# A Mamba-style mixer on eight cores: in-projection, convolution, SiLU and x projection ordered by halves of the tokens

## The diff under test

The loops over chunks become loops over halves, and over chunks within a half. Units of the first half go to the four banks `bank`, those of the second half to the four banks `rot`. The taps and the SiLU act on 512 columns at a time instead of 1024, so there are 24 tap instructions instead of 12 and 8 SiLU instructions instead of 4. `project_x` runs eight times with half the matmuls. GpSimd still waits for the last tap before it splits the next weights.

```diff
--- before.py
+++ after.py
@@ -266,7 +266,7 @@
         psO, psK = psOK[:, 0:HALF], psOK[:, HALF:]
         bank = [psS[0][:, 0:HALF], psS[0][:, HALF:SK], psS[1][:, 0:HALF], psS[1][:, HALF:SK]]
         rot = [psO, psK, psT[0][:, :], psT[1][:, :]]
-        xc_bank = [*bank, *rot]
+        xc_bank = (bank, rot)
         rot_of_tile = {2: 0, 3: 1, 5: 2, 6: 3}
         out_bank = [b[:, 0:D] for b in (bank[0], bank[1], rot[0], rot[1], bank[2], rot[2], rot[3], bank[3])]
 
@@ -666,7 +666,7 @@
                 pool.tensor_copy(hs2[:, :, k, H * k:H * k + H], hsel).then_inc(c3_ready, 1)
             pool.memset(reg_big[0:REG, :], BIG).then_inc(c3_ready, 1)
 
-            pool.wait_ge(conv_step, (TAPS - 1) * EC)
+            pool.wait_ge(conv_step, 2 * (TAPS - 1) * EC)
             pool.wait_ge(wqkv_in, 16)
             split_weight(wqkvh, wqkvl, wqkv_s, w3_split, NC)
 
@@ -828,19 +828,19 @@
             act.preload_act_table(ACT.Silu)
             act.wait_ge(pad_ready, 1)
 
-            def conv_input(c):
-
-                for n in range(2):
-                    act.wait_ge(xc_mm, 2 * c + n + 1)
-                    act.activation(CV[:, c, HALF * n:HALF * n + HALF], xc_bank[2 * c + n], ACT.Identity,
-                                   bias=vec[:, V_CB + c:V_CB + c + 1],
-                                   scale=vec[:, V_CW + TAPS * c + TAPS - 1:V_CW + TAPS * (c + 1)]).then_inc(tap_last, 1)
-                    act.copy(XCP[:, c, 8 * n:8 * n + 8, TAPS - 1:],
-                             xc_bank[2 * c + n].rearrange("p (b s) -> p b s", b=8)).then_inc(xc_ready, 1)
-
-            def conv_silu(c):
-                act.wait_ge(conv_step, (TAPS - 1) * (c + 1))
-                act.activation(XCS[:, c, :], CV[:, c, :], ACT.Silu).then_inc(xcs_ready, 1)
+            def conv_input(n, c):
+
+                act.wait_ge(xc_mm, EC * n + c + 1)
+                act.activation(CV[:, c, HALF * n:HALF * n + HALF], xc_bank[n][c], ACT.Identity,
+                               bias=vec[:, V_CB + c:V_CB + c + 1],
+                               scale=vec[:, V_CW + TAPS * c + TAPS - 1:V_CW + TAPS * (c + 1)]).then_inc(tap_last, 1)
+                act.copy(XCP[:, c, 8 * n:8 * n + 8, TAPS - 1:],
+                         xc_bank[n][c].rearrange("p (b s) -> p b s", b=8)).then_inc(xc_ready, 1)
+
+            def conv_silu(n, c):
+                cols = slice(HALF * n, HALF * n + HALF)
+                act.wait_ge(conv_step, (TAPS - 1) * (EC * n + c + 1))
+                act.activation(XCS[:, c, cols], CV[:, c, cols], ACT.Silu).then_inc(xcs_ready, 1)
 
             def z_silu(u):
 
@@ -848,18 +848,26 @@
                 act.wait_ge(z_mm, u + 1)
                 act.activation(Z[:, c, HALF * n:HALF * n + HALF], rot[c], ACT.Silu).then_inc(z_ready, 1)
 
-            conv_input(0)
-            conv_input(1)
-            conv_silu(0)
-            conv_input(2)
-            conv_silu(1)
-            conv_input(3)
+            conv_input(0, 0)
+            conv_input(0, 1)
+            conv_input(0, 2)
+            conv_silu(0, 0)
+            conv_input(0, 3)
+            conv_silu(0, 1)
+            conv_input(1, 0)
+            conv_silu(0, 2)
+            conv_input(1, 1)
+            conv_silu(0, 3)
+            conv_input(1, 2)
+            conv_input(1, 3)
+            conv_silu(1, 0)
             z_silu(0)
-            conv_silu(2)
             z_silu(1)
+            conv_silu(1, 1)
             z_silu(2)
+            conv_silu(1, 2)
             z_silu(3)
-            conv_silu(3)
+            conv_silu(1, 3)
 
 
             act.preload_act_table_set("natural_log_exp_and_others")
@@ -1286,15 +1294,17 @@
             dve.tensor_copy(hsel32[:, :].rearrange("p (c h) -> p c h", c=2 * NC),
                             blk.unsqueeze(1).broadcast_to([P, 2 * NC, HC])).then_inc(qg_step, 1)
 
-            for c in range(EC):
-                dve.wait_ge(tap_last, 2 * (c + 1))
-                dve.wait_ge(xc_ready, 2 * (c + 1))
-                cv = CV[:, c, :].rearrange("p (b s) -> p b s", b=B)
-                for k in range(TAPS - 1):
-                    w = vec[:, V_CW + TAPS * c + k:V_CW + TAPS * c + k + 1]
-                    if k > 0:
-                        dve.wait_ge(conv_step, (TAPS - 1) * c + k)
-                    dve.scalar_tensor_tensor(cv, XCP[:, c, :, k:k + S], w, cv, ALU.mult, ALU.add).then_inc(conv_step, 1)
+            for n in range(2):
+                for c in range(EC):
+                    dve.wait_ge(tap_last, EC * n + c + 1)
+                    dve.wait_ge(xc_ready, EC * n + c + 1)
+                    cv = CV[:, c, HALF * n:HALF * n + HALF].rearrange("p (b s) -> p b s", b=B // 2)
+                    for k in range(TAPS - 1):
+                        w = vec[:, V_CW + TAPS * c + k:V_CW + TAPS * c + k + 1]
+                        if k > 0:
+                            dve.wait_ge(conv_step, (TAPS - 1) * (EC * n + c) + k)
+                        dve.scalar_tensor_tensor(cv, XCP[:, c, B // 2 * n:B // 2 * n + B // 2, k:k + S], w, cv, ALU.mult, ALU.add
+                                                 ).then_inc(conv_step, 1)
             dve.wait_ge(aexp_ready, 1)
             dve.tensor_scalar(a_neg[:, :], a_exp[:, :], -1.0, None, ALU.mult).then_inc(a_ready, 1)
             dve.wait_ge(abs_ready, 1)
@@ -1316,7 +1326,7 @@
             dve.wait_ge(ssm_step, 6)
             dve.tensor_tensor(hC, hs, x_C, ALU.mult).then_inc(ssm_step, 1)
 
-            dve.wait_ge(xcs_ready, EC)
+            dve.wait_ge(xcs_ready, 2 * EC)
             for n in range(2):
                 cols = slice(HALF * n, HALF * n + HALF)
                 dve.wait_ge(y_mm, n + 1)
@@ -1773,32 +1783,41 @@
                     pe.wait_ge(z_ready, c + 1)
                 project_in(rot[c], E_IN + P * c, n, z_mm)
 
-            def project_x(c):
-
-                pe.wait_ge(xcs_ready, c + 1)
+            def project_x(n, c):
+
+                pe.wait_ge(xc_ready, EC)
+                pe.wait_ge(xcs_ready, EC * n + c + 1)
                 for ps, q in ((x_delta, 0), (x_B, 1), (x_C, 2)) + (((x_first, None),) if c == 0 else ()):
-                    for g in range(G):
+                    for g in (2 * n, 2 * n + 1):
                         w = ident[:, 0:GR] if q is None else wx_s[:, c, GR * q:GR * q + GR]
                         mm = pe.matmul(ps[GR * g:GR * g + GR, :], w, XCS[:, c, GT * g:GT * g + GT],
                                        start=(c == 0 or q is None), stop=(q is None or c == EC - 1))
-                    if c == EC - 1:
+                    if n == 1 and c == EC - 1:
                         mm.then_inc(dbl_mm, 1)
 
-            for u in range(2 * EC):
-                if u == 3:
-
-                    pe.wait_ge(qg_std, 1)
-                project_in(xc_bank[u], P * (u // 2), u % 2, xc_mm, 2 * (u + 1) if u < 2 else None)
+            for n in range(2):
+                for c in range(EC):
+                    if n == 0 and c == 3:
+
+                        pe.wait_ge(qg_std, 1)
+                    if n == 1 and c == 0:
+
+                        pe.wait_ge(xnl_ready, 4)
+                    project_in(xc_bank[n][c], P * c, n, xc_mm, 2 * (n + 1) if c == 0 else None)
             pe.wait_ge(wx_ready, 4)
-            project_x(0)
+            project_x(0, 0)
+            project_x(0, 1)
             z_unit(0)
-            project_x(1)
+            project_x(0, 2)
             z_unit(1)
+            project_x(0, 3)
             z_unit(2)
-            project_x(2)
+            project_x(1, 0)
             z_unit(3)
+            project_x(1, 1)
             z_unit(4)
-            project_x(3)
+            project_x(1, 2)
+            project_x(1, 3)
             z_unit(5)
             z_unit(6)
```

## What the kernel has to compute

```python
def mixer(x, W_in, conv_w, conv_b, W_x, A_log, D, W_out):   # applied to layernorm(x), x is (16, 64, 256)
    xz = jnp.einsum('bld,ed->ble', x, W_in)
    xc, z = jnp.split(xz, 2, axis=-1)                        # 512 channels each
    xc = silu(causal_depthwise_conv(xc, conv_w) + conv_b)    # 4 taps along the 64 tokens of a batch
    x_dbl = jnp.einsum('ble,fe->blf', xc, W_x)
    delta = jax.nn.softplus(x_dbl[..., :1])
    Bm = x_dbl[..., 1:17]
    C = x_dbl[..., 17:]
    dA = jnp.exp(delta * -jnp.exp(A_log))
    dBx = delta * Bm * xc[..., :16]
    h_t = dA_t * h_(t-1) + dBx_t                             # scan along the tokens
    y = jnp.sum(h * C, axis=-1)[..., None] + xc * D
    return jnp.einsum('ble,de->bld', y * silu(z), W_out)

x = x + cross_attention(layernorm(x), ctx, mask)
x = x + mixer(layernorm(x))
x = x + masked_self_attention(layernorm(x))
```

## The kernel as it stood

| | before |
|---|---|
| median of 3 runs | 249.47 us (249.31 to 250.01) |
| the profiled execution | 248.64 us; span of its slowest core 246.8 us |
| PE busy in the span | 219.7 us (89%) |
| DVE busy | 183.0 us (74%) |
| ACT busy | 158.2 us (64%) |
| POOL busy | 103.8 us (42%) |
| stretch of the change | about 163.5 to 193 us of the span |

### One profiled run, no edit

How to read it: one execution, slowest core, us unless ns; L and a number is a source line. 1 busy time by engine, 2 the same in 40 slices (tenths; PEclk the granted TensorE clock), 3 DMA queues, 4 the chain that set the end, 5 groups by cost and what they waited for, 6 DMA issues and landing times.

```text
span 246.8 us, 5814 instructions; the slowest of 8 cores (244.5 to 246.8 us)
## 1 busy us (share of the span) xinstructions
PE 219.7 (89%) x2121; PEld 173.6 (70%) x2121; DVE 183.0 (74%) x621; ACT 158.2 (64%) x431; POOL 103.8 (42%) x151
## 2 busy tenths in 40 slices
PE   0596999899999999999999997199999898999984
PEld 0345687788888888888887885198666687776962
DVE  4259758887888989999899885276982799833932
ACT  3153559798888889888889862067956611375220
POOL 0051319898698638978643103200016142070210
PEclk9997999999999999999999999869999999999995
DMA  6999443026130362211000001300000000000000
GB/s 127 269 279 301 169 105 88 0 85 160 60 88 1 103 197 68 66 64 56 14 1 3 4 0 22 118 3 1 0 3 0 0 0 1 3 0 3 0 3 21
DMA packets 7875, 15.33 MB, mean 62 GB/s; under 512 B 1440, under 2 KB 4768, under 8 KB 7840
## 3 DMA queue, kind: packets, MB, share of 16 engines
q1 hardware_dynamic: 7840, 14.89, 21.3%
HBM read 14.75 MB, written 0.13 MB: 60 GB/s over the span
## 4 chain that ended last, share of the span: by engine, by line
PE 62%; DVE 16%; ACT 7%; issue 5%; POOL 4%; DMA 4%; SPq 1%; POOLq 0%; DVEq 0%
PE psT L1562 10%; PE psOK L1501 9%; PE psOK L1509 8%; PE psOK L1576 7%; PE psS L1546 5%; PE psS L1759 4%; DMA arena<-wk 4%; PE psOK L1759 2%; PE psT L1759 2%; PE psOK L1584 2%; DVE arena L1324 2%; PE psOK L1597 2%; DVE stat L938 2%; PE psS L1782 2%; DVE arena L950 2%
## 5 line engine op out<-in xcount | busy, mean ns | idle before, releaser
L747 ACT ACTIVATE arena<-arena 128x256 f32<-128x256 f32 x112 | 55.6, 503 | 0.7 <-DVE arena L1046 0.7
L1046 DVE CUSTOM_DVE_ANT_0 arena<-psS,arena 128x256 f32<-128x256 f32 x128 | 46.5, 420 | 4.0 <-issue 4.0
L532 POOL TENSOR_TENSOR cl<-arena,ch 128x256 fp32r<-128x256 f32 x32 | 24.9, 810 | 36.7 <-DVE ch L992 36.7
L755 ACT COPY arena<-psT 128x512 f32<-128x512 f32 x64 | 33.8, 580 | 2.4 <-PE psT L1562 2.4
L1562 PE MATMUL psT<-cst,arena 128*128 128x128 f32 x256 | 33.3, 273 | 0.5 <-ACT arena L755 0.5
L1562 PEld LDWEIGHTS psT<-cst,arena 128*128 128x128 f32 x256 | 29.2, 140 | 3.1 <-ACT arena L755 0.8
L1478 PE MATMUL psT<-cst,arena 128*128 128x128 f32 x32 | 6.5, 355 | 17.3 <-DVE arena L950 9.4
L747 ACT ACTIVATION_READ_ACCUMULATOR arena<-arena 128x1 f32 x112 | 21.8, 194 | 0.0
L595 POOL TENSOR_TENSOR arena<-arena,cst 128x256 f32<-128x256 f32 x16 | 9.8, 614 | 28.1 <-DVE arena L1052 27.9
L1576 PE MATMUL psOK<-arena 128*32 128x128 f32 x512 | 20.6, 279 | 0.0
L1509 PE MATMUL psOK<-wvh,ch 128*128 128x256 f32 x64 | 19.8, 310 | 0.0
(11 more groups left out here) (250 smaller groups left out, 571.5 us busy)
## 6 DMA issues: line engine op xcount, KB each, us to landing
arena<-ctx_tail SPq DMA_DIRECT2D x8, 512.0 KB, 4.2
win_then_head<-mask_head SPq DMA_DIRECT2D x8, 384.0 KB, 4.2
arena<-mask_tail SPq DMA_DIRECT2D x8, 256.0 KB, 6.6
X<-x SPq DMA_DIRECT2D x4, 256.0 KB, 5.5
win_then_head<-winT SPq DMA_DIRECT2D x1, 1024.0 KB, 12.8
arena<-wqkv SPq DMA_DIRECT2D x1, 768.0 KB, 4.5
late_weights<-woutT SPq DMA_DIRECT2D x1, 512.0 KB, 14.1
arena<-wq SPq DMA_DIRECT2D x1, 256.0 KB, 7.1
```

Source lines behind the costliest of these rows:

```text
L532: low_part = pool.tensor_tensor(cl[h][:, c, cols], ctx_t[h][:, c, cols], ch[h][:, c, cols].bitcast(F32), ALU.subtract)
L747: act.activation(SM[g % 2][:, k, :], SM[g % 2][:, k, :], ACT.Exp, bias=least(g, k), scale=-1.0, accum_out=sums[:, g % 4, k:k + 1]).then_in ...
L755: act.copy(PT[g % 2][:, 2 * h:2 * h + 2].rearrange("p k t q -> p (k t q)"), psT[h][:, :]).then_inc(pt_ready, 1)
L1046: dve.tensor_tensor_reduce(SM[g % 2][:, k, :], ps_s[k][:, TAIL * (g % 2):TAIL * (g % 2) + TAIL], msk_b[s % 2][:, TAIL * j:TAIL * j + TAIL] ...
```

## Timing with the edit

The kernel now needs 2.5% more time.

The changed kernel is slower. Its ratio to the kernel before is 1.0247, with a 95% interval of 1.0183 to 1.0311. Two of its four executions, 269.25 and 280.25 us, had cores at a lower granted clock and are left out; the two others took 255.05 and 255.40 us, 5.7 us above the 249.5 us of the kernel before. The profiled execution took 255.40 us, with a span of 253.6 us on its slowest core.

The account below looks back on a forecast made before the run. The prediction took TensorE, then ScalarE, as the bound before; ScalarE's 0.9 us gain would leave TensorE holding softplus, delta's input at 187.71 + 0.75 + 0.4 = 188.9, delivered about 189.2 against 189.4 us: gain 0.2, 249.3 us (248.5 to 250.2).

Parts of the forecast that it names:

- half of a projection costs half, 0.75 us: Last x projection on TensorE: half of it, 0.75 us, comes ahead of the rest; last half starts at 188.9 us.
- The slower side: Late taps, GpSimd's weight split moved into the softplus chain, less dense half projections: together about +1 us, 250.5 us; chance 0.18.
- ScalarE's table would load about 0.9 us sooner: ScalarE before softplus: about 0.4 us from a 512-column last SiLU, nearly half a microsecond from TensorE's earlier fourth z unit.
- TensorE, and no longer ScalarE, holds softplus back: Start of softplus: TensorE's last half projection delivers delta's input at about 189.2 us, against 189.4 us before.
- The taps: VectorE: starts about 1.3 us earlier, 24 instructions take 17.8 us instead of 15.4, ending near 185.2 us, not binding.
- More switches between z units and projections, about 0.2 us each: TensorE before softplus: two more switches between projection and z units, at about 0.2 us each, 0.4 us in the sum.
- All behind softplus is unchanged: Everything after softplus starts: claimed unchanged, so the 0.2 us gain before it is the whole gain.

## Review

### Why the prediction was wrong

The prediction was a gain of 0.2 us, 249.3 us in a range of 248.5 to 250.2 us; the kernel took 255.05 and 255.40 us, 2.5% more than before (ratio 1.0247, 1.0183 to 1.0311). The main cause of the loss is that the x projection of half the tokens uses only two of the four groups of 32 columns of TensorE's array (column groups) and takes as long as one of all tokens: 1.42 us for 12 instructions, against 1.43 us for 24 before. This put softplus, which makes delta behind the last projection, 5.0 us later. With each half spread over all four groups, and all else of the change kept, the kernel took 249.57 us, the same as before (ratio 1.0018, 0.9997 to 1.0039).

- *The step that failed: half of a projection costs half, 0.75 us.* The prediction priced the x projection by its number of instructions, 1.50 us for 24, and held the work in total unchanged, so that its sum had one half projection of 0.75 us more ahead of softplus and nothing for the others. A half measured 1.42 us for 12, and there are eight of them. From the last in-projection unit to softplus, the halves on the chain took 3.15 + 1.42 + 1.42 + 1.85 + 1.42 + 1.87 = 11.1 us; spread over four groups they took 1.67 + 0.79 + 0.79 + 1.01 + 0.79 + 1.05 = 6.1 us. The 5.0 us between them are the distance by which softplus was late. The trace before already had the warning: its 24 instructions last 379 ns each by the profile, together 9.1 us, in 1.50 us of busy time, a depth of six. In a half it is three (12 of 379 ns in 1.49 us). Work that overlaps isn't priced by a count, one must ask what lets it overlap.
- *The slower side.* The prediction did name that the half projections with two column groups might run less densely, as a part of some 1 us, and gave slower a chance of 0.18. The mechanism was the right one; its size, 5 us, could have been worked out from the trace before, by giving each group its own time: six instructions in 1.43 us, 0.24 us each.
- *ScalarE's table would load about 0.9 us sooner.* It didn't: 27.2 us after the first unit instead of 24.4 us, as the SiLU of the fourth z unit stands ahead of it and TensorE reached that unit late, for the same cause.
- *TensorE, and no longer ScalarE, holds softplus back.* This was right. ScalarE waited 2.23 us for TensorE's last projection, where the chain before went through its SiLU and table load.
- *The taps (three of the convolution's four, on VectorE).* Right to 0.2 us: the 24 took 17.99 us (predicted 17.8 us), began 3.7 us after the first unit instead of 5.2 us (predicted 1.3 us earlier), and ended 1.1 us later by that measure (predicted 1 us). The chain from the first unit to softplus holds no wait for them.
- *More switches between z units and projections, about 0.2 us each.* Right: a z unit behind a projection took 1.58 us, as before.
- *All behind softplus is unchanged.* Nearly: softplus to the matmuls of y went from 3.8 to 4.0 us. About 1.6 us of the 6.8 us by which the slowest core's span grew lie outside of the stage: 0.7 us in when it began, 0.9 us in the last attention, where four of the eight cores had a granted clock below 1.00 (0.55 on the slowest core from 244 to 246.5 us). No run here shows that the change caused either; the mean span of the eight cores grew by 5.0 us only.

With the x projection whole again and all else by halves, the kernel took 248.74 us (ratio 0.9968, 0.9948 to 0.9987), and softplus began 24.6 us after the first unit instead of 25.9 us, the matmuls of y 28.74 us instead of 29.65 us. So halves of the taps and SiLUs bring a little together with the order of the z units that this run needed; which of the two does it no run here shows.

With the same matmuls as before but the x projection ordered by pairs of groups, the kernel took 252.19 us (ratio 1.0105, 1.0061 to 1.0148). Here a projection took 1.89 us for 24: more than the 1.43 us of the groups in turn, and less than two halves of 1.42 us, since the second pair's matmuls overlapped in part with the first's. The changed kernel had no such overlap to draw on: a z unit on all 128 columns stood behind a half. The Trainium skill, TensorE: Matmul & The Clock Gate, Part 3, lists a speedup of 2.38 for three matmuls with 32 output columns packed beside each other; no run here packs three. Four groups against two is a factor of 2.0 in the traces of this case (12 instructions in 1.42 us, 24 in 1.43 us).

### What to carry to other kernels

Where small matmuls are packed side by side in TensorE's array, price each column group by what streams through it, and take the fullest; the count of instructions alone misled here. Such a price holds only while the instructions take the groups in turn: with six instructions in each group either way, 0, 1, 2, 3 in turn took 1.43 us, and the pair 0 and 1 ahead of the pair 2 and 3 took 1.89 us. Before splitting such work along an axis, look whether that axis is also the one that spreads it over the groups: if so, lay the axis out anew so that each part fills all groups (here 128 tokens of each half in every group), or leave that one step whole. When a trace shows many more nanoseconds of matmuls than of busy time, the ratio is the depth of overlap, six before and three after here, and a change can lose it without changing a single duration.

### What was unexpected of the hardware

Reordering the very same matmuls cost 1.0% of the kernel: groups in turn 0, 1, 2, 3 took 1.43 us for 24, the pair 0 and 1 ahead of the pair 2 and 3 took 1.89 us. TensorE overlapped the two pairs in part, without any help from the program. And twice as many matmuls of half the columns were no slower: over four groups, 24 instructions of 128 columns, with their 24 weight loads, took 0.79 us, 33 ns for each, where 24 of 256 columns took 1.43 us.
